# Attention scores in a fused transformer layer: one row tile of TensorE for each head of a pair

**Profile.** One profiled execution on the slowest core, in us unless ns is written; L12 is line 12 of the kernel. 1 busy time (PEld: TensorE's weight loads), 2 busy tenths in 40 slices (PEclk: granted clock), 3 DMA queues, 4 the chain that ended last, 5 costly groups with the idle time before them and its releaser, 6 DMA issues.

```text
span 1223.3 us, 28679 instructions
## 1 busy us (share of the span) xinstructions
PE 1094.7 (89%) x8941; PEld 443.6 (36%) x8941; DVE 904.8 (74%) x2010; ACT 846.9 (69%) x1234; POOL 699.0 (57%) x1275
## 2 busy tenths in 40 slices
PE   2589999999999799979999699996999999999824
PEld 0223334344343334324343343433343443433222
DVE  5787987878888587857888488885878788785131
ACT  2127677877777677766778577775787877777832
POOL 5223364757567385745848275672857575645542
PEclk9869999999999899989999899998999999999966
DMA  3341414041232314040141402323140412200000
GB/s 111 69 105 46 103 39 97 24 107 40 77 75 63 82 35 106 24 124 25 44 106 29 106 20 79 73 63 72 46 105 20 110 32 73 60 28 3 27 9 9
DMA packets 100795, 75.38 MB, mean 62 GB/s; under 512 B 8544, under 2 KB 100448, under 8 KB 100640
## 3 DMA queue, kind: packets, MB, share of 16 engines
q1 hardware_dynamic: 100640, 73.43, 24.1%
HBM read 39.19 MB, written 34.08 MB: 60 GB/s over the span
## 4 chain that ended last, share of the span: by engine, by line
PE 81%; DVE 8%; issue 4%; ACT 4%; POOL 3%; DMA 0%; SPq 0%; ACTq 0%; POOLq 0%; DVEq 0%
PE scores L408 21%; PE scoresT L393 16%; PE sums L425 14%; PE sums L435 7%; PE sums L429 6%; PE misc L485 5%; PE misc L517 4%; DVE neg_max L800 4%; PE misc L475 2%; PE misc L493 1%; PE misc L441 1%; PE misc L527 1%; PE misc L500 1%; PE misc L531 1%; ACT hT L621 1%
## 5 line engine op out<-in xcount | busy, mean ns | idle before, releaser
L800 DVE TENSOR_REDUCE neg_max<-scores 128x1 f32<-128x512 f32 x1000 | 667.9, 686 | 205.2 <-PE scores L408 201.1
L672 ACT ACTIVATE probs<-scoresT 128x1024 f32<-128x1024 f32 x512 | 514.2, 1021 | 164.4 <-PE scoresT L393 163.1
L922 POOL TENSOR_SCALAR_AFFINE_SELECT diag<-probs 128x256 f32<-128x256 f32 x512 | 210.8, 413 | 351.8 <-ACT probs L672 336.9
L408 PE MATMUL scores<-k_rows,q_rows 96*128 96x512 bf16 x1000 | 386.7, 390 | 25.3 <-DVE neg_max L800 11.7
L393 PE MATMUL scoresT<-q_rows,k_rows 100*128 100x512 bf16 x1024 | 308.1, 382 | 2.1 <-ACT probs L672 2.1
L425 PE MATMUL sums<-probs,one_only 128*32 128x512 f32 (+3 forms) x2048 | 192.9, 449 | 26.5 <-issue 23.0
L408 PEld LDWEIGHTS scores<-k_rows,q_rows 96*128 96x128 bf16 x1000 | 96.3, 96 | 323.6 <-DVE neg_max L800 143.4
L393 PEld LDWEIGHTS scoresT<-q_rows,k_rows 100*128 100x128 bf16 x1024 | 96.2, 100 | 109.1 <-issue 56.1
L435 PE MATMUL sums<-probs,v_one 128*32 128x128 f32 (+2 forms) x1536 | 119.6, 383 | 0.0
L429 PE MATMUL sums<-diag,v_only 128*32 128x128 f32 x2048 | 107.6, 282 | 0.0
L425 PEld LDWEIGHTS sums<-probs,one_only 128*32 128x32 f32 x2048 | 41.0, 108 | 129.8 <-issue 90.2
(11 more groups left out here) (144 smaller groups left out, 1181.0 us busy)
## 6 DMA issues: line engine op xcount, KB each, us to landing
part_dram<-parts SPq DMA_DIRECT2D x192, 128.0 KB, 2.3
q_rows<-part_dram SPq DMA_DIRECT2D x32, 384.0 KB, 5.3
k_rows<-part_dram SPq DMA_DIRECT2D x32, 384.0 KB, 8.0
x_in<-in_L_attn_embedded_dram SPq DMA_DIRECT2D x16, 256.0 KB, 2.8
xn_dram<-xn SPq DMA_DIRECT2D x16, 256.0 KB, 2.2
x_res<-in_L_attn_embedded_dram SPq DMA_DIRECT2D x16, 256.0 KB, 7.8
xn_res<-xn_dram SPq DMA_DIRECT2D x16, 256.0 KB, 8.9
out_dram<-o_sb SPq DMA_DIRECT2D x16, 256.0 KB, 2.4
```

The source lines that it names most:

```text
L408: nc.tensor.matmul(max_bank(b, u, hp), q_rows[b.buf][0:ROWS_ALL, pair, qt * P:(qt + 1) * P], k_rows[b.buf][0:ROWS_ALL, 2 * pair + hp, :], ...
L672: nc.scalar.activation(probs[s % RING][:, :, :], scoresT[s % 2][:, :, :], ACT.Exp, scale=INV_SQRT_S).then_inc(sm["exp_done"], 1)
L800: nc.vector.tensor_reduce(neg_max[:, 2 * (u // T) + hp, u % T:u % T + 1], max_bank(b, u, hp), AX_X, ALU.max, negate=True).then_inc(sm["max ...
L922: nc.gpsimd.affine_select(out=diag[s % RING][:, :, :], in_=probs[s % RING][:, :, kt * P:(kt + 1) * P], compare_op=ALU.is_ge, fill=0.0, bas ...
```

**Old kernel.**

- Median of 3 executions: 1230.2 us (1224.63 to 1231.44)
- Span of the profiled execution: 1223.3 us
- Mean granted TensorE clock in the span: 0.955
- TensorE busy: 1094.7 us (89%)
- VectorE busy: 904.8 us (74%)
- ScalarE busy: 846.9 us (69%)
- GpSimd busy: 699.0 us (57%)
- TensorE's share of the chain that ended last: 81%

**Reference program.**

```python
def layer(x):                                  # x: 16 x 512 x 128
    a = layernorm(x)
    q, k, v = a @ Wq.T + bq, a @ Wk.T + bk, a @ Wv.T + bv      # 16 heads of 8
    p = softmax(q @ k.T / sqrt(512)) * triu(ones)              # mask after the softmax
    a = layernorm(a + p @ v) * gamma + beta
    x = x + layernorm(a)
    h = gelu(ternary_linear(layernorm(x), w_up))               # 128 -> 512
    return x + layernorm(ternary_linear(h, w_down))            # 512 -> 128
```

**Patch.** Head 0 of a pair gets partitions 0 to 49 of `q_rows` and `k_rows` (48 rows and 2 of the maxima) and head 1 partitions 64 to 113, so that each matmul of the scores reads one head's rows alone. `k_rows` holds a pair where it held a head; its zeros and their setup go. `score_unit` is split in halves: head 1's transposed score is issued behind head 0's maximum, ahead of the sums, and head 0's behind head 1's maximum. The wait for the exponential goes with the first half, and the transposed scores are complete ahead of the unit's other matmuls instead of behind them.

```diff
-ROWS_ALL = 2 * ROWS
-ROWS_M = ROWS_ALL + 4
+ROW_TILE = 64
+ROWS_M = ROWS + 2
...
-        one_rows = sb("one_rows", [4, 2, S], BF16)
+        one_rows = sb("one_rows", [2, PAIRS, S], BF16)
...
-        k_rows = [sb(f"k_rows{n}", [P, H, S], BF16) for n in range(2)]
+        k_rows = [sb(f"k_rows{n}", [P, PAIRS, S], BF16) for n in range(2)]
...
-                    r = ROWS_ALL + 2 * hp
+                    r = ROW_TILE * hp + ROWS
                     sp.dma_start(q_rows[b.buf][r:r + 2, 4 * g:4 * g + 4, :],
...
                         for hp in range(2):
-                            dst = rows[prep.buf][ROWS * hp:ROWS * hp + ROWS, :, :]
-                            if which:
-                                dst = dst.rearrange("k (r hp) q -> k hp r q", hp=2)[:, hp]
-                            sp.dma_start(dst,
+                            sp.dma_start(rows[prep.buf][ROW_TILE * hp:ROW_TILE * hp + ROWS, :, :],
                                          part_dram[which].rearrange("(r hp) k q -> hp k r q", hp=2)[hp]
...
-            def score_unit(b, s):
+            def score_half(b, s, hp):
 
                 pair, kt = 2 * (s // 8) + s % 2, (s // 2) % T
-                if s == 0 and b.reg is None and b.offset == 0:
-                    pe.wait_ge(sm["ffT_copied"], 1)
-                    pe.wait_ge(sm["one_rows_in"], DMA * 2 * PAIRS)
-                    wait(pe, sm["max_done"], b, 2 * UNITS, 2 * LEAD)
-                if s % 16 == 0:
-                    wait(pe, sm["shift_loaded"], b, 4 * DMA, 2 * DMA * (s // 16 + 1))
-                wait(pe, sm["exp_done"], b, UNITS, s - 1)
-                for hp in range(2):
-                    h = 2 * pair + hp
-                    last = nc.tensor.matmul(scoresT[s % 2][:, hp, :], k_rows[b.buf][0:ROWS_M, h, kt * P:(kt + 1) * P],
-                                            q_rows[b.buf][0:ROWS_M, pair, :], start=True, stop=True)
-                last.then_inc(sm["scoresT_ready"], 1)
+                if hp == 1:
+                    if s == 0 and b.reg is None and b.offset == 0:
+                        pe.wait_ge(sm["ffT_copied"], 1)
+                        pe.wait_ge(sm["one_rows_in"], DMA * 4)
+                        wait(pe, sm["max_done"], b, 2 * UNITS, 2 * LEAD)
+                    if s % 16 == 0:
+                        wait(pe, sm["shift_loaded"], b, 4 * DMA, 2 * DMA * (s // 16 + 1))
+                    wait(pe, sm["exp_done"], b, UNITS, s - 1)
+                r = ROW_TILE * hp
+                mm = nc.tensor.matmul(scoresT[s % 2][:, hp, :], k_rows[b.buf][r:r + ROWS_M, pair, kt * P:(kt + 1) * P],
+                                      q_rows[b.buf][r:r + ROWS_M, pair, :], start=True, stop=True)
+                if hp == 0:
+                    mm.then_inc(sm["scoresT_ready"], 1)
 
             def max_unit(b, u, hp):
...
-                nc.tensor.matmul(max_bank(b, u, hp), q_rows[b.buf][0:ROWS_ALL, pair, qt * P:(qt + 1) * P],
-                                 k_rows[b.buf][0:ROWS_ALL, 2 * pair + hp, :], start=True, stop=True
+                r = ROW_TILE * hp
+                nc.tensor.matmul(max_bank(b, u, hp), q_rows[b.buf][r:r + ROWS, pair, qt * P:(qt + 1) * P],
+                                 k_rows[b.buf][r:r + ROWS, pair, :], start=True, stop=True
                                  ).then_inc(sm["scores_ready"], 1)
...
                 for s in range(UNITS):
                     if units_of_max(i, s):
                         max_unit(*units_of_max(i, s), 0)
+                    if has(i, "attend"):
+                        score_half(i, s, 1)
 
                     late = s % 16 == LAG
                     if step_of(i, s) and not late:
                         sum_step(*step_of(i, s))
                     if units_of_max(i, s):
                         max_unit(*units_of_max(i, s), 1)
+                    if has(i, "attend"):
+                        score_half(i, s, 0)
...
-                    if has(i, "attend"):
-                        score_unit(i, s)
                     if step_of(i, s) and late:
                         sum_step(*step_of(i, s))
...
-            def setup_rows():
-
-                for n in range(2):
-                    nc.vector.memset(k_rows[n][0:ROWS_ALL, :, :].bitcast(F32), 0.0).then_inc(sm["k_zeroed"], 1)
-
```

More of the change, by code:

```diff
@@ L196, in build @@
         o_sb = sb("o_sb", [P, T, D])
-        names = """weights_in ff_in consts_set ident_set ident_made ones_made one_rows_set one_rows_made one_rows_in
-            k_zeroed values_zeroed w_transposed w_copied bv_done abs_done abs_summed thr_done neg_done
+        names = """weights_in ff_in consts_set ident_set ident_made ones_made one_rows_made one_rows_in
+            values_zeroed w_transposed w_copied bv_done abs_done abs_summed thr_done neg_done
             tern_done diff_done ternary_done ffT_done ffT_copied""".split()
@@ L278, in _ @@
             for n in range(2):
-                for pair in range(PAIRS):
-                    sp.dma_start(k_rows[n][ROWS_ALL:ROWS_M, 2 * pair:2 * pair + 2, :], one_rows[:, :, :]
-                                 ).then_inc(sm["one_rows_in"], DMA)
+                for hp in range(2):
+                    r = ROW_TILE * hp + ROWS
+                    sp.dma_start(k_rows[n][r:r + 2, :, :], one_rows[:, :, :]).then_inc(sm["one_rows_in"], DMA)
             def shift_out(b, g):
@@ L334, in body @@
                     wait(sp, sm["scoresT_ready"], i, UNITS, UNITS, setup)
-                    if prep.reg is None and prep.offset < 2:
-                        sp.wait_ge(sm["k_zeroed"], prep.offset + 1)
                     for which, rows in ((0, q_rows), (1, k_rows)):
                         for hp in range(2):
-                            dst = rows[prep.buf][ROWS * hp:ROWS * hp + ROWS, :, :]
-                            if which:
-                                dst = dst.rearrange("k (r hp) q -> k hp r q", hp=2)[:, hp]
-                            sp.dma_start(dst,
+                            sp.dma_start(rows[prep.buf][ROW_TILE * hp:ROW_TILE * hp + ROWS, :, :],
                                          part_dram[which].rearrange("(r hp) k q -> hp k r q", hp=2)[hp]
@@ L867, in body @@
                                                     ).then_inc(sm["xs_done"], 1)
-                            if prep.reg is None and prep.offset == 0:
-                                setup_rows()
                         if s == 29:
@@ L887, in _ @@
             nc.gpsimd.memset(ones[:, :], 1.0).then_inc(sm["ones_made"], 1)
-            nc.gpsimd.memset(one_rows[:, :, :], 1.0).then_inc(sm["one_rows_set"], 1)
+            nc.gpsimd.memset(one_rows[:, :, :], 1.0).then_inc(sm["one_rows_made"], 1)
             pool.wait_ge(sm["ident_set"], 2)
@@ L892, in _ @@
                                         pattern=[[-1, P]], channel_multiplier=1).then_inc(sm["ident_made"], 1)
[L894 to L899, removed]
             pool.wait_ge(sm["consts_set"], 1)
```

**Effect.** The kernel now needs 6.7% more time.

The changed kernel takes 1309.56 us (median of 4 executions, 1307.59 to 1313.77), the kernel before, beside it, 1228.45 us. The ratio is 1.0665, with a 95% interval of 1.0621 to 1.0709. The prediction was 1100 us, range 1040 to 1170.

A forecast was written before the change was run, and what follows sets the result against it. The prediction took TensorE as setting the pace before the change and VectorE as the floor after it: 600 us of mid-kernel become 527, 130 us less over some 1,060 us of units, giving 1100 us, range 1040 to 1170.

The forecast's parts named there:

- The 130 us of gain: Over some 1,060 us of units, the middle's 12% cut was to take 130 us off the kernel's time.
- Row tiles stream side by side: In each adjacent max/scoresT pair, two 512-column matmuls on different array rows overlap, hiding 0.43 us of scoresT.
- TensorE loses 220 us, 512 units of 0.43 us: Over all 512 units, TensorE's work falls by up to 220 us, not all of it reaching the end.
- VectorE then becomes the floor, and at 88% busy the middle is 12% shorter: In the 600 us of mid-kernel, VectorE's 464.16 us busy becomes the limit; at 88% busy, 527 us remain.
- The earlier wait takes back some of the rest: The wait for the exponential, now ahead of sums and second maximum, costs part of the remaining gain; no size given.
- Slower at about 1250 us, if tiles do not overlap or drain and the wait stalls the maxima: Rival for the whole kernel: no overlap or drains at shape changes, while the earlier wait stalls maxima; about 1250 us, slower 0.07.

The follow-up runs named there:

- six units put back: The changed kernel with units 0, 1, 13, 15, 17 and 26 in the order of before, both transposed-score halves at the unit's end: 1245.96 us, ratio 1.0161.

**Why the prediction was wrong.**

The main cause of the 6.65% is the place of the wait for the exponential. The change put head 1's transposed score, and with it this wait, behind the unit's first maximum, ahead of the sums and the second maximum. Whenever ScalarE is late, TensorE now stops there, VectorE gets no second maximum, and the slack that hid ScalarE's long pieces is gone. TensorE's wait for the exponential rose from 2.1 to 77.5 us, its idle time in a turn from 3.60 to 11.35 us.

Two runs show it. With the wait turned back behind the second maximum, and the same row tiles, the kernel took 1228.98 us, 80 us less than the changed kernel. With the wait alone moved up in the kernel before, it took 1250.81 us instead of 1229.32, although pauses of TensorE at the loop's jumps became 24.5 us shorter in that run. The kernel with the wait turned back also finishes the transposed scores behind the unit's other matmuls again; that part of the 80 us was not run by itself.

Half of the loss sits at the turn's end, where table load, Gelu and table load hold ScalarE for 4.5 us. With only units 0 and 1 of 32 in the old order, the changed kernel took 1267.49 us, 42 us less.

The forecast of 1100 us is 210 us off, in two parts. The 130 us of gain that it expected did not come even with the wait turned back (1228.98 us, as before), and the early wait took 80 us more.

Point by point:

- *Row tiles stream side by side.* Right. Maximum and transposed score start at the same time, and the next matmul starts 0.32 us behind the pair, where it started 0.31 us behind a single maximum. Seven units without other matmuls are 0.33 to 0.43 us shorter. With the tiles kept and the order of before, the kernel took 1213.74 us, 1.4% less than before.
- *TensorE loses 220 us, 512 units of 0.43 us.* Too large. In units with a full-array matmul the saving is small: 0.13 us in units 28 to 30 of a turn's 32. The two extracts below show why. Before, a projection starts 0.23 us after a maximum, and the next matmul 0.86 us after that; in the changed kernel these are 0.32 and 1.06 us, 0.29 us more in all. Half the units have such a matmul. The Trainium skill, "TensorEngine Tiling (Array Packing)", Key Properties, says that a change of tiling mode drains the array. The longer steps agree with it, but no run here separates a drain from other reasons.

The kernel before, TensorE in order of time:

```profile
466.44 0.39 PE L408 MATMUL scores<-k_rows,q_rows 96*128 96x512 bf16 x1
466.67 1.02 PE L517 MATMUL misc<-xrT,upT 128*128 128x512 f32 x2
467.53 0.59 PE L393 MATMUL scoresT<-q_rows,k_rows 100*128 100x512 bf16 x2
```

The changed kernel, up to the pair at 496.02 us that starts next:

```profile
494.64 0.39 PE L405 MATMUL scores<-k_rows,q_rows 48*128 48x512 bf16 x1
494.65 0.39 PE L388 MATMUL scoresT<-q_rows,k_rows 50*128 50x512 bf16 x1
494.96 1.12 PE L518 MATMUL misc<-xrT,upT 128*128 128x512 f32 x2
```

- *VectorE then becomes the floor, and at 88% busy the middle is 12% shorter.* This step failed, and with it the 130 us of gain. It took a mean of busy times as a limit that the kernel would approach. In the changed kernel's middle VectorE is busy 413.64 of 600 us, 69%, less than the 77% before. The stages of the neighbouring sequences stand in fixed units, and TensorE meets each engine's pieces in turn: ScalarE's Gelu and normalisations, GpSimd's mask, VectorE's maxima. In units 18 to 21, 23 and 24 of a turn, which have no other matmuls, the saving was 0.08 us at most; in units 20 and 21 VectorE was busy from end to end already in the kernel before. Even with the wait put back, the saved time came back as waits: busy 4.5 us less and idle 5.1 us more in a turn, and 1228.98 us. The Trainium skill, "TensorEngine Tiling (Array Packing)", PSUM Bottleneck, says that tiling speeds up TensorE but not the evacuation of PSUM. The 26.3 and 21.4 us that TensorE waited in that run for exponentials and maxima, which read PSUM, agree with it; another 31.6 us were waits for the mask, which does not read PSUM.
- *The earlier wait takes back some of the rest.* This step failed too, in its size: the mechanism was named, but it took 80 us where no gain was left to take back. The bare mean of ScalarE (74% busy in the middle) hides that its work comes in stretches of up to 4.5 us, while two buffers of transposed scores give little more than one unit's slack when the wait stands behind the unit's first maximum, and two when it stands at the unit's end. With the wait turned back behind the second maximum, unit 1, which meets it after the Gelu, still took 5.69 us instead of 3.56: the down projection then stood behind the wait.
- *Slower at about 1250 us, if tiles do not overlap or drain and the wait stalls the maxima.* The second half of this rival is what happened; the first did not, though 0.29 us of the saving went wherever a full-array matmul stood between two pairs. The kernel came out slower than this rival, too.
- *The clock* was left out. Behind the new idle stretches TensorE was granted 0.50, its lower level of 1.2 GHz, so that the down projection in unit 1 took 3.15 us instead of 1.95. Over the span the mean granted clock fell from 0.955 to 0.923. What the clock alone costs was not run by itself.

**What to carry to other kernels.**

When a matmul is moved to sit beside another, ask what wait moves with it, and what work then stands behind that wait in the engine's order. Price it at the longest stretch of the engine waited for, not at its mean busy share; here two buffers hid 4.5 us of ScalarE's work when the wait came last in the unit and not when it came behind the first maximum or ahead of the down projection. A saving on an engine that feeds three others by turns reaches the end only as far as each fixed piece of the others leaves room, and in this kernel row tiles saved most in units without full-array matmuls between them.

**What the runs showed of the hardware.**

- Two matmuls of 512 columns, on 48 and 50 rows in different halves of the array and into different banks, run in the time of one: both start at the same time, and the next matmul starts 0.32 us behind them, where it starts 0.31 us behind a single one. With a full-array projection between two such pairs, the projection started 0.09 us later, and the matmul behind it 0.20 us later, than between matmuls of the full array.
- TensorE with less to do was granted a lower clock after idle stretches: with six units put back, it idled 1.68 of 4 us and was then granted 0.50 for 10 us, in which the 512-column sums took 1.93 us instead of 1.07.
- A switch of ScalarE between Exp and Gelu took one table load of 1.28 us here, and the work before and after it followed within 0.02 us.
